# First layer's score operands: nine stacked products in 72 rows instead of six in 48 and zero rows to 96, query stack by one transfer

## The edit

The stacks hold all nine pairs of parts, in 72 rows. The three rows for the maxima follow at row 72. The query stack is the three parts, three times over, read by one transfer whose source has an outer dimension of three with no step. The key stack repeats each part three times, in three transfers. The zero rows and their memsets are gone, and the memset of ones begins at row 64. The semaphore of the query stack counts 16 for a batch instead of 48. The second layer keeps `stack_queries` and `stack_keys`.

```diff
-M0 = 96
+M0 = 9 * D0
 M0E = M0 + 3
...
             eng.wait_ge(S["dq0_w"], 32 * (b + 1))
-            stack_queries(eng, b, dq0[b], QS0[b % 2], D0, "q0_in")
+            if b >= 1:
+                eng.wait_ge(S["q0_in"], 16 * b)
+            eng.dma_start(QS0[b % 2][0:M0].rearrange("p h t -> p (h t)"),
+                          dq0[b].rearrange("j d h t -> (j d) (h t)").unsqueeze(0).broadcast_to([3, 3 * D0, H0 * P])).then_inc(S["q0_in"], 16)
...
             eng.wait_ge(S["dk0_w"], 16 * (b + 1))
-            stack_keys(eng, b, dk0[b], KS0[b % 2], D0, "k0_in")
+            if b >= 1:
+                eng.wait_ge(S["k0_in"], 48 * b)
+            for part in range(3):
+                one = dk0[b][part:part + 1].rearrange("j d h t -> j d (h t)")
+                eng.dma_start(KS0[b % 2][3 * part * D0:3 * (part + 1) * D0].rearrange("p h t -> p (h t)"),
+                              one.broadcast_to([3, D0, one.shape[2]])).then_inc(S["k0_in"], 16)
...
-                    pe.wait_ge(S["q0_in"], 48 * (b + 1))
+                    pe.wait_ge(S["q0_in"], 16 * (b + 1))
...
             def zero_pads(i):
-                v.memset(QS0[i][0:M0].bitcast(F32), 0.0)
-                v.memset(KS0[i][0:M0].bitcast(F32), 0.0)
-                v.memset(KS0[i][M0:P].bitcast(F32), ONES).then_inc(S["set_pad"], 1)
+                v.memset(KS0[i][P // 2:P].bitcast(F32), ONES).then_inc(S["set_pad"], 1)
```

More of the change, by code:

```diff
@@ L20 @@
 FC = FF // P
-R0 = 6 * D0
 R1 = 6 * D1
-M0 = 96
+M0 = 9 * D0
 M0E = M0 + 3
```

## The program it belongs to

```python
# layer 0: 32 query heads of 8 features, 8 key heads, 4 query heads for each key head
q = (x @ Wq + bq).reshape(B, L, KVH, GROUPS, 8).transpose(0, 2, 3, 1, 4)
k = (ctx @ Wk + bk).reshape(B, S, KVH, 8).transpose(0, 2, 1, 3)
scores = einsum('bkgld,bksd->bkgls', q, k) * 8 ** -0.5 + mask
attn = softmax(scores); out = einsum('bkgls,bksd->bkgld', attn, v)
x = layer_norm(out @ Wo + bo + x) * gamma + beta
# layer 1: 16 heads of 16 features in the same manner, then
# hidden + (gelu(layer_norm(hidden) @ fc) @ proj)
```

## Where the time went without the edit

| | before |
|---|---|
| median of 3 runs | 284.92 us (284.08 to 286.0) |
| profiled execution | 284.1 us, its span 282.3 us |
| PE busy | 215.7 us (76%) |
| DVE busy | 148.7 us (53%) |
| ACT busy | 138.9 us (49%) |
| mean granted TensorE clock | 0.915 |
| DMA | 25.64 MB, mean 91 GB/s |
| q1 (SyncE's transfers) | 22.93 MB, 34.2% of 16 engines' span |
| q10 (ScalarE's transfers) | 2.37 MB, 3.4% of 16 engines' span |
| DVE memset of 96 rows of a query stack (L622) | 2 x 1.76 us |

### Profiler output for the unedited kernel

The page is one execution under the profiler, slowest core; times in us unless marked ns, Lnnn a source line. Parts: engine busy times, 40 slices in busy tenths (PEclk is TensorE's granted clock), DMA queues, the critical chain, the costliest instruction groups (busy, mean ns, idle before and its releaser), DMA issues. The chain is left out here.

```text
span 282.3 us, 5198 instructions
## 1 busy us (share of the span) xinstructions
PE 215.7 (76%) x1825; PEld 172.5 (61%) x1825; DVE 148.7 (53%) x385; ACT 138.9 (49%) x325; POOL 73.4 (26%) x104
## 2 busy tenths in 40 slices
PE   8702602956959669688989939999999997969975
PEld 7602502816638347366587537778778887868864
DVE  6831800731755779747889749567534643411200
ACT  2230101514642856628649725548976748273330
POOL 1425800704051641604114103103212220010100
PEclk9985855695997999979999997999999999989999
DMA  6668687844444363841723333112204022000000
GB/s 202 177 144 214 122 188 239 263 113 76 114 74 123 76 138 69 136 120 37 117 69 77 96 76 79 45 41 52 60 0 105 2 51 56 4 19 2 19 20 19
DMA packets 33387, 25.64 MB, mean 91 GB/s; under 512 B 24400, under 2 KB 29904, under 8 KB 32720
## 3 DMA queue, kind: packets, MB, share of 16 engines
q1 hardware_dynamic: 30174, 22.93, 34.2%
q10 hardware_dynamic: 3186, 2.37, 3.4%
HBM read 18.82 MB, written 6.16 MB: 89 GB/s over the span
## 5 line engine op out<-in xcount | busy, mean ns | idle before, releaser
L673 DVE TENSOR_REDUCE negm<-VB 128x4 f32<-128x512 f32 x64 | 41.7, 680 | 33.1 <-PE VB L325 33.1
L325 PE MATMUL VB<-KS,QS 96*128 96x128 bf16 x256 | 23.6, 235 | 21.0 <-DMA QS<-dq 11.3
L930 ACT ACTIVATE prob<-AB 128x512 f32<-128x512 f32 x64 | 33.6, 628 | 6.2 <-PE AB L341 6.1
L451 PE MATMUL AB<-yT,w_fc 128*128 128x128 f32 x256 | 33.1, 285 | 4.5 <-ACT prob L936 3.2
L325 PEld LDWEIGHTS VB<-KS,QS 96*128 96x128 bf16 x256 | 19.3, 106 | 26.8 <-DMA QS<-dq 11.5
L451 PEld LDWEIGHTS AB<-yT,w_fc 128*128 128x128 f32 x256 | 31.4, 200 | 5.3 <-ACT prob L936 3.7
L264 PE MATMUL VB<-w_pj,hT 128*128 128x256 f32 x128 | 29.4, 382 | 1.6 <-ACT hT L968 1.6
L968 ACT ACTIVATE hT<-AB,col 128x128 f32<-128x128 f32 x64 | 18.3, 368 | 19.6 <-PE AB L451 19.5
L264 PEld LDWEIGHTS VB<-w_pj,hT 128*128 128x128 f32 x128 | 23.8, 190 | 5.4 <-ACT hT L968 2.4
L680 DVE TENSOR_REDUCE negm<-VB 128x4 f32<-128x512 f32 x32 | 20.5, 683 | 8.9 <-PE VB L396 8.8
L269 PE MATMUL AB<-xTs,w_qk 128*128 128x128 f32 x64 | 12.4, 357 | 14.1 <-DMA cTs<-in_cT 14.1
(11 more groups left out here) (110 smaller groups left out, 413.4 us busy)
## 6 DMA issues: line engine op xcount, KB each, us to landing
QS<-dq SPq DMA_DIRECT2D x14, 192.0 KB, 3.0
QS<-dq SPq DMA_DIRECT2D x14, 128.0 KB, 2.9
dk<-k1p SPq DMA_DIRECT2D x8, 192.0 KB, 5.3
KS<-dk SPq DMA_DIRECT2D x8, 192.0 KB
dq<-q1p SPq DMA_DIRECT2D x8, 192.0 KB, 2.5
dq<-qkp SPq DMA_DIRECT2D x12, 96.0 KB, 2.6
KS<-dk SPq DMA_DIRECT2D x8, 128.0 KB
w_fc<-in_wfc SPq DMA_DIRECT2D x1, 1024.0 KB, 8.9
```

The source lines that it names most:

```text
L325: last = mm(bank[:, j * P:(j + 1) * P], QS0[b % 2][0:M0, k * G0 + j], KS0[b % 2][0:M0, k], start=j == 0, stop=not masked, skip_group_check ...
L451: last = mm(bank[:, m * P:(m + 1) * P], w_fc[:, c, r * P:(r + 1) * P], yT[:, c], start=m == 0 and c == 0, stop=c == C - 1, skip_group_chec ...
L673: v.tensor_reduce(negm0[:, k * TH:(k + 1) * TH], VR.bank("max0", b, k)[:].rearrange("p (g k) -> p g k", g=TH), AX.X, ALU.max, negate=True) ...
L930: a(prob0[k][:].rearrange("p h t -> p (h t)"), AR.bank("exp0", b, k)[:], ACT.Exp).then_inc(S["a_free"], 1)
```

## Timing with the edit

Change in run time: +15.0%.

The change makes the kernel slower: 327.64 us (326.57 to 329.65) against 285.21 us (284.08 to 286.0), each a median of 4 runs; ratio 1.150, 95% interval 1.143 to 1.157. The profiled execution has a span of 327.8 us against 282.3, 45.5 us more. Three later runs, 279.97 us in one kernel and 287.59 and 289.09 us in another, were in a slower state of the chip; medians contain them, ratios do not.

A forecast was written before the change was run, and what follows sets the result against it. Up to about 180 us, handovers in which TensorE waits for data were taken to bound the kernel, after that nearly full TensorE. Terms +20, +30, +9 and +1 made 60 us on 285, so 345; range 312 to 375.

The forecast's parts named there:

- Such a copy runs on three engines: New query transfer: its outer repeat of three puts the copy on three of sixteen DMA engines.
- 13 us on each engine: New query stack: 576 KB is 197 kB on each of three engines, 13 us against about 3.
- The rate of 15 GB/s per engine: DMA rate taken from 164 us of the old trace: 228 GB/s at 0.95 of sixteen engines.
- About 3 us before, so 10 us later per batch: Query stack: plain row copies landed 3.0, 2.9 and 3.4 us after issue; the new copy comes 10 us later per batch.
- Batches 0 and 1: +20: Query stacks of batches 0 and 1: no slack to hide the later landing, +20 us.
- the three issue waits: +30: Three TensorE waits marked issue, 8.7 us, ahead of the max products, read as late stacks: no slack, +30 us.
- batches 2, 3, 6: +9: Query stacks of batches 2, 3 and 6: some slack, about +3 us each, +9 us.
- The memsets: 0: Two 1.76 us memsets go, but VectorE waits for data behind them: 0 gained.
- matrix work is the same: TensorE: as many products, only with fewer rows, so matrix work is unchanged.
- More key bytes, +1: Key stacks: more key bytes to transfer add 1 us.
- 0.8 was forecast: Issue queue: two issues fewer per query stack give back 0.8 us of queue time.

## Review

### Why the prediction was right in direction and too high

**Main cause.** The query stack of 576 KB is fetched by one copy whose source has a repeat of three as its outermost dimension, and such a copy keeps about three of the sixteen DMA engines busy. With the same 576 KB fetched by one copy whose repeat lies inside a dimension of 24 rows, the kernel took 286.9 us instead of 327.6 (before: 285.2 us); with three plain copies 290.9 us. So this form accounts for 41 of the 42 us; the bytes, which are the same in all three, do not. In the trace of the changed kernel the DMA moves 61 to 89 GB/s at 0.18 to 0.26 of sixteen engines from 202 to 211 us, where TensorE waits for the last stack; in the one with the repeat inside, 193 and 209 GB/s at 0.59 and 0.83 in the second and third full microsecond after the issue of the last stack (164 to 166). With six pairs, no byte more and three copies as before, but the repeats on the query side, the kernel took 309.6 us.

**"Such a copy runs on three engines": held.** It was read from microseconds of the old trace at a share of 0.13 to 0.23 behind key copies of the same form. The Trainium skill's page DMA: Bandwidth & Descriptors, section "Why a DMA increments its semaphore by 16 and not by 1", picks the largest number up to 16 that divides the outermost size of both sides, 3 here. By that rule the copy with 24 rows outside gets 12 engines; the trace agrees as far as shares can tell, with three engines' worth in the one and up to 13 busy, other transfers among them, in the other.

**"13 us on each engine": too slow.** The rate of 15 GB/s per engine came from a microsecond of the old trace in which nearly all sixteen were busy, and 646 of its 666 packets were under 512 bytes, so it was mostly another transfer than a stack. From 202 to 211 us of the changed kernel's trace, 74 GB/s at a share of 0.20 is 23 GB/s for each busy engine, so 197 kB take about 8.6 us (an estimate from this rate). With what else was on these engines, the profile's chain of waits, each step followed back to what released it, has 10.2, 11.8 and 13.6 us for the stacks of batches 4, 5 and 7.

**"About 3 us before, so 10 us later per batch": the step that failed most.** The 3 us were the median landing of single query copies of both layers. Where TensorE waits, a stack took longer: with the same 576 KB by the copy with the repeat inside, the chain of waits has 6.1 and 6.3 us for batches 4 and 5, so the form of the change costs 4.1 and 5.6 us there, not 10. From the first query issue to the first product the last batch took 9.5 us before (159.5 to 169.0) and 15.7 us after (197.2 to 212.9): 6.2 us more. Part of the 9.5 us is the price of the key copies, which repeat parts in the same form: with three plain query copies this stretch took 10.6 us beside repeating key copies and 7.3 us beside plain ones, and the kernel 290.9 and 274.9 us.

**"Batches 0 and 1: +20; the three issue waits: +30; batches 2, 3, 6: +9": 31 us of waiting in place of 59.** TensorE's wait ahead of `max0` grew by 6.9 us in batch 0 and by 18.2 us in batch 1, of which 10.9 us were spent on the context load before: 14 us for the two. It grew by 13.9 us in batches 4, 5 and 7 together, which is where most is missing, and by 3.2 us in batches 2 and 3. Batch 6 shows no wait there, but a second-layer copy queued behind its stack made TensorE wait 5.7 us. With only batches 0 and 1 in the changed form the kernel ends 5.7 us later than with none; the six later ones bring 31, the clock's share included.

**The clock was left out.** Idle time grew by 30.6 us only; 14.9 us of the 45.5 are TensorE's own, busy longer with as many matmuls, at a mean granted clock of 0.823 instead of 0.915. In the longest waits it falls to 0.50, the lower of its levels of 1.2 and 2.4 GHz, and the first products after the wait still run there (0.50 from 213 to 214 us of the changed kernel's trace). The sum had the wait's length and not what the work behind it loses. That missing term made up, by luck, for half of the error in the terms above: the forecast of 345 us came within 18 us.

**"The memsets: 0": held; "matrix work is the same": in number only.** The matmuls are as many, but lost the time just named to the clock. VectorE is busy 4.8 us less (143.9 against 148.7) and the end does not move by it: with the repeat inside and the memsets still gone, the kernel took 286.9 us. "More key bytes, +1" cannot be told from the spread in that run (ratio 1.003, 0.999 to 1.008). The issue of a query stack took 0.3 to 0.8 us less on SyncE's queue (0.73 to 0.79 us against 1.07 to 1.54); 0.8 was forecast.

**What stays open.** Three plain query copies took 4 us more than the one with the repeat inside (290.9 and 286.9 us). In their traces the gap is there at the opening: TensorE gets the context load at 52.1 us and 47.8 us. Whether that comes from the issues or from how the rows fall on the engines was not tried. The plain key copies were tried for both layers at once, so which layer's cost the 16 us is not known; and the number of engines is read from shares, not seen engine by engine.

### What to carry to other kernels

Ahead of joining transfers, look at the outermost dimension of both sides: a repeat of three there kept a whole copy on about three engines here, and cost 41 us of 327.6. Put the rows outside and the repeat inside, and order the other operand's rows to match, or issue plain copies. In a profile such a copy shows as a DMA share near 3/16 at 60 to 90 GB/s in a stretch in which the compute engines wait; cut the wait into windows of a microsecond to see it, since the mean over the changed kernel (27.1% and 3.1% for the two queues) shows nothing. And take the old transfer's time from the wait in question, not from a median over all its copies, before the difference to the new one is added.

### What the runs showed of the hardware

- A busy engine moved more when few were busy: 23 GB/s with three of them (74 GB/s at 0.20, from 202 to 211 us of the changed kernel) and 15.7 GB/s with thirteen (209 GB/s at 0.83, with the repeat inside, a microsecond in which 4 of 33 packets were under 512 bytes). The transfers in the two stretches are not the same in all else, so the cause is not shown.
- The same form was costly in the key copies too, which had it before the change. In the changed kernel with three plain query copies, making the key copies of both layers plain, with six more and three more issues per batch, gave 16 us (290.9 to 274.9 us).
- Transfers issued behind the slow one were late. The second batch's query parts (two transfers of 96 KB), issued from 22.5 us by the queue that carries the first query stack, are in the changed kernel's chain for 15.3 us; the second query stack could be issued only at 40.0 us, before at 30.5 us and with three plain query copies at 32.6 us:

```profile
22.93 15.33 DMA dq<-qkp
```
